# Prologue of a four-stage attention kernel: queries computed once and repeated by transfers, weight scaling moved beside the last batch, maxima spread through an identity column

### What does this kernel compute?

```python
x = x + L0_xattn(layernorm(x), ctx, ctx)    # 16 heads of 8, x (16, 56, 128), ctx (16, 1500, 128)
x = x + L0_ffn(layernorm(x))                # 128 -> 384 -> 128, quantized
x = x + L1_xattn(layernorm(x), ctx)         # 3 slot iterations with a GRU
x = x + L1_ffn(layernorm(x))                # 8 experts, 128 -> 512 -> 128

# L0_xattn: q = xq @ Wq.T + bq, k = xk @ Wk.T + bk, v = xv @ Wv.T + bv
#   softmax(q k / sqrt(8)) v per head, then @ Wo.T
# L0_ffn:
def act_qdq(x):                              # one scale for the whole tensor
    scale = max(max(abs(x)) / 32767, 1e-12)
    return clip(round(x / scale), -32768, 32767) * scale
# weights: each block of 32 is rounded to 4 bits by its own scale, max(abs) / 7
x = act_qdq(x); up = act_qdq(x @ w_up.T); gate = act_qdq(x @ w_gate.T)
sig = fixed_qdq_u16(sigmoid(gate)); gate = act_qdq(gate * sig)
o = act_qdq(gate * up); return o @ w_down.T
```

### Which lines change?

- The queries are no longer multiplied again in four groups with threefold columns: the one result, its fp16 high part and a new low part, is copied to the three row blocks of `q_rep` by twelve transfers, eight on ScalarE's queue and four on SyncE's.
- GpSimd stacks batch 0's queries ahead of batch 1's split; ScalarE copies batch 1's context later.
- Batch 2's queries and split come ahead of the row squares of batches 0 and 1; inside the batches the squares follow one batch later. SyncE issues batch 1's key stack ahead of the rows of batch 1.
- w0 is loaded into `w0T`, scaled and rounded beside batch 15, turned in place after it.
- Each global maximum is spread by a matmul with a broadcast column and the identity, one for each partial maximum; up and gate take three maxima of 896 columns, not six of 448.
- The down product waits for each half of the rounding, and filler matmuls go from 5 to 2 and from 9 to 5.

```diff
...
@@ -151,9 +149,9 @@
         normed = early[:, 0:T]
-        w0 = early[:, T:T + 3 * FFN0].rearrange("p (m i) -> p m i", m=3)
-        w0_blocks = early[:, T:T + 3 * FFN0].rearrange("p (k i) -> p k i", i=WBLOCK)
-        wq_rep = early[:, 2048:2048 + 3 * 128].rearrange("p (g r) -> p g r", g=GROUPS)
+        q_lo = early[:, T:T + T // 2].bitcast(F16)
+        w0 = w0T[:].rearrange("p (m k) i -> p m (k i)", m=3)
+        w0_blocks = w0T[:].rearrange("p k (b i) -> p (k b) i", i=WBLOCK)
         wqT, wkT, wvT = (early[:, 2432 + 128 * i:2432 + 128 * (i + 1)] for i in range(3))
...
@@ -357,6 +353,7 @@
+        AMAX_PARTS = (1, F0, F0, F0, 2)
         PROJ = (MAXB + 1, MISC)
@@ -412,8 +409,8 @@
         k_list = [(wkT, "wkT"), (wvT, "wvT"), (bias_qkv[:], "bias_qkv")]
-        param_list = [(wqT, "wqT"), (head_mask[:], "head_mask"), (wq_rep, "wq_rep"), (bq_rep[:], "bq_rep"),
-                      (slot_mask[:], "slot_mask"), (block_mask[:], "block_mask"), (ident32[:], "ident"), (w0, "w0"), (ones[:], "ones"), (woT[:], "woT")]
+        param_list = [(wqT, "wqT"), (head_mask[:], "head_mask"), 
+                      (slot_mask[:], "slot_mask"), (block_mask[:], "block_mask"), (ident32[:], "ident"), (w0, "w0"), (woT[:], "woT")]
         param_list += [(t[3 * GR:STACK_ROWS].rearrange("p g c -> p (g c)"), "shift_rows") for t in kstack]
@@ -451,15 +448,21 @@
                 stack(b, p)
-                if isinstance(b, int) and b == 0:
-                    load_rows(1)
-                load_rows(b + 2)
-            turn(0, 0)
-            turn(1, 1)
+                load_rows(b + 1)
+            sp.wait_ge(q_lo_done, 2)
+            for g in range(GROUPS):
+                sp.dma_start(q_rep[2 * GR:3 * GR, g, :], q_lo[GR * g:GR * (g + 1), :]).then_inc(q_rep_loaded, 16)
+            stack(0, 0)
+            load(2, 0)
+            load(3, 1)
+            stack(1, 1)
+            load_rows(1)
+            load_rows(2)
             sp.dma_start(pick_sum[:], dram["pick_sum"]).then_inc(picks_loaded, 16)
             stack(14, 0)
+            load_rows(15)
             stack(15, 1)
@@ -469,6 +472,7 @@
             sp.wait_ge(x1_done, 4)
+            sp.wait_ge(w0_rounded, 1)
             for dst, name in later_list:
@@ -536,32 +540,33 @@
             split(0, 0)
-            split(1, 1)
             pool.wait_ge(params, PARAMS)
             plain_queries(0, 0)
-            pool.wait_ge(w0_step, 3)
-            nc.gpsimd.tensor_tensor(w0_blocks, w0_blocks, blocks(w0_inv), ALU.mult).then_inc(w0_divided, 1)
-            pool.wait_ge(q_hi_done, 2 + 2 * GROUPS)
-            pool.wait_ge(q_lo_done, 2 * GROUPS)
+            pool.wait_ge(q_rep_loaded, 16 * 3 * GROUPS)
             stacked_queries(0, 0)
-            pool.wait_ge(w0_step, 4)
-            nc.gpsimd.tensor_tensor(w0_blocks, w0_blocks, blocks(w0_scale), ALU.mult).then_inc(w0_rounded, 1)
+            split(1, 1)
             plain_queries(1, 1)
-            row_squares(0)
-            row_squares(1)
                 plain_queries(b + 2, p)
-                row_squares(b + 2)
-            turn(0, 0)
+                row_squares(b + 1)
+            stacked_queries(1, 1)
+            split(2, 0)
+            plain_queries(2, 0)
+            row_squares(0)
+            row_squares(1)
             turn(1, 1)
             stacked_queries(15, 1)
+            row_squares(15)
+            pool.wait_ge(w0_step, 3)
+            nc.gpsimd.tensor_tensor(w0_blocks, w0_blocks, blocks(w0_inv), ALU.mult).then_inc(w0_divided, 1)
+            pool.wait_ge(w0_step, 4)
+            nc.gpsimd.tensor_tensor(w0_blocks, w0_blocks, blocks(w0_scale), ALU.mult).then_inc(w0_rounded, 1)
@@ -657,35 +662,31 @@
-            for b in range(2):
+            def context_high(b):
                 act.wait_ge(ctx_loaded[b], 16)
                 nc.scalar.copy(ctx_hi[:, b, :], ctx32[:]).then_inc(ctx_split_hi, 1)
-                if b == 0:
-                    act.wait_ge(ready, 3)
-                    layernorm_sd(0)
-                    act.wait_ge(constants, 1)
-                    k_high(0, 0, 0)
-                    k_high(0, 0, 1)
-            act.wait_ge(params, PARAMS)
+            context_high(0)
+            act.wait_ge(ready, 3)
+            layernorm_sd(0)
+            act.wait_ge(constants, 1)
+            k_high(0, 0, 0)
+            k_high(0, 0, 1)
             for i in range(2):
                                      bias=bias_qkv[:, 0:1]).then_inc(q_hi_done, 1)
-            for i in range(2 * GROUPS):
-                act.wait_ge(q_ready, i + 3)
-                g, h = i // 2, i % 2
-                nc.scalar.activation(q_rep[:, g, bass.ts(h, HALF)], ps[0:3 * GR, (2 + i) % 4, 0:HALF], ACT.Identity,
-                                     bias=bq_rep[:, g:g + 1]).then_inc(q_hi_done, 1)
             k_high(0, 0, 2)
+            act.wait_ge(q_hi_done, 2)
+            for r in range(2):
+                for g in range(GROUPS):
+                    nc.scalar.dma_start(q_rep[GR * r:GR * (r + 1), g, :], q_hi[GR * g:GR * (g + 1), :]).then_inc(q_rep_loaded, 16)
+            context_high(1)
             for c in range(NCH):
                     load_table(ACT.Exp)
-                if c == 8:
-                    act.wait_ge(w0_turned, 3)
-                    nc.scalar.copy(w0T[:].rearrange("p (k m) i -> p k (m i)", k=3), ps[:, 0:3, 0:3 * 128]).then_inc(w0_done, 1)
@@ -717,6 +718,9 @@
             load_table(ACT.Sigmoid)
+            act.wait_ge(w0_turned, 1)
+            nc.scalar.copy(w0T[:].rearrange("p (k m) i -> p k (m i)", k=3), ps[:, 0:3, 0:3 * 128]).then_inc(w0_done, 1)
@@ -752,8 +756,9 @@
             act.wait_ge(unit_done, 2)
-            magic_added(gate[:, last, :], q_unit[:, 4:5])
-            magic_removed(gate[:, last, :], out_rounded)
+            for h in range(2):
+                magic_added(gate[:, last, bass.ts(h, HALF)], q_unit[:, 4:5])
+                magic_removed(gate[:, last, bass.ts(h, HALF)], out_rounded)
@@ -915,23 +920,13 @@
+            for i in range(2):
+                dve.wait_ge(q_hi_done, i + 1)
+                nc.vector.scalar_tensor_tensor(out=q_lo[:, bass.ts(i, HALF)], in0=ps[:, i, 0:HALF], scalar=bias_qkv[:, 0:1],
+                                               in1=q_hi[:, bass.ts(i, HALF)], op0=ALU.add, op1=ALU.subtract).then_inc(q_lo_done, 1)
+            k_low(0, 0, 2)
             dve.wait_ge(params, PARAMS)
             nc.vector.tensor_copy(ident[:], ident32[:]).then_inc(ready, 1)
-            step(nc.vector.tensor_reduce(w0_scale[:], w0_blocks, AX.X, ALU.max, apply_absolute_value=True), w0_step, 1)
-            step(nc.vector.tensor_scalar(w0_scale[:], w0_scale[:], 1.0 / 7.0, 1e-12, ALU.mult, ALU.max), w0_step, 2)
-            nc.vector.reciprocal(w0_inv[:], w0_scale[:]).then_inc(w0_step, 1)
-            for i in range(2 * GROUPS):
-                g, h = i // 2, i % 2
-                dve.wait_ge(q_hi_done, i + 3)
-                rows = slice(2 * GR, 3 * GR)
-                dst = q_rep[rows, g, bass.ts(h, HALF)]
-                nc.vector.scalar_tensor_tensor(out=dst, in0=ps[rows, (2 + i) % 4, 0:HALF], scalar=bq_rep[rows, g:g + 1],
-                                               in1=dst, op0=ALU.add, op1=ALU.subtract).then_inc(q_lo_done, 1)
-            k_low(0, 0, 2)
-            dve.wait_ge(w0_divided, 1)
-            nc.vector.tensor_scalar(w0, w0, MAGIC, MAGIC, ALU.add, ALU.subtract).then_inc(w0_step, 1)
             for c in range(NCH):
@@ -1004,8 +999,13 @@
             evacuate_output(BATCH - 2)
+            step(nc.vector.tensor_reduce(w0_scale[:], w0_blocks, AX.X, ALU.max, apply_absolute_value=True), w0_step, 1)
+            step(nc.vector.tensor_scalar(w0_scale[:], w0_scale[:], 1.0 / 7.0, 1e-12, ALU.mult, ALU.max), w0_step, 2)
+            nc.vector.reciprocal(w0_inv[:], w0_scale[:]).then_inc(w0_step, 1)
             gathered_attention()
             late_attention(0)
+            dve.wait_ge(w0_divided, 1)
+            nc.vector.tensor_scalar(w0, w0, MAGIC, MAGIC, ALU.add, ALU.subtract).then_inc(w0_step, 1)
             for h in range(2):
@@ -1059,13 +1059,10 @@
-            def scale_of(k, parts):
-                if parts > 1:
-                    chain(nc.vector.reduce_max(amax[:, k:k + 1], amax_part[:, k, 0:parts], AX.X))
-                nc.vector.tensor_scalar(amax_diag[:], ident32[:], (amax if parts > 1 else amax_part[:, :, 0])[:, k:k + 1], None, ALU.mult).then_inc(amax_diag_done, 1)
+            def scale_of(k):
                 dve.wait_ge(amax_spread, k + 1)
-                chain(nc.vector.reduce_max(amax_all[:, k:k + 1], ps[:, 7, 0:128], AX.X))
+                chain(nc.vector.reduce_max(amax_all[:, k:k + 1], ps[:, 7, 0:128 * AMAX_PARTS[k]], AX.X))
                 if k < 3:
@@ -1086,16 +1083,16 @@
             def part_max(k, i, t):
-                chain(nc.vector.tensor_reduce(amax_part[:, k, i:i + 1], t, AX.X, ALU.max, apply_absolute_value=True))
```

(70 more changed lines are left out.)

### What did one profiled run look like?

The page is one execution under the profiler, slowest core; times in us unless marked ns, Lnnn a source line. Parts: engine busy times, 40 slices in busy tenths (PEclk is TensorE's granted clock), DMA queues, the critical chain, the costliest instruction groups (busy, mean ns, idle before and its releaser), DMA issues.

```text
span 816.8 us, 23803 instructions
## 1 busy us (share of the span) xinstructions
PE 691.3 (85%) x8887; PEld 493.4 (60%) x8887; DVE 588.2 (72%) x1092; ACT 537.6 (66%) x1164; POOL 436.6 (53%) x476
## 2 busy tenths in 40 slices
PE   4787999999999999997824678888788875999997
PEld 2255777777777777775512468887777862444443
DVE  4965788788888887886786667778777755566663
ACT  3355677776777777766362599899988962455554
POOL 1859577777777777710000034766656520466664
PEclk9789999999999999999776978999888995899999
DMA  6315544444444444230400504432540531112100
GB/s 197 110 40 164 152 126 133 131 129 131 130 130 130 132 129 132 78 66 14 185 0 1 234 2 157 175 141 85 216 173 2 185 129 38 40 40 78 40 0 23
DMA packets 26543, 85.73 MB, mean 105 GB/s; under 512 B 5780, under 2 KB 7316, under 8 KB 26468
## 3 DMA queue, kind: packets, MB, share of 16 engines
q1 hardware_dynamic: 26472, 84.77, 32.7%
HBM read 65.46 MB, written 0.46 MB: 81 GB/s over the span
## 4 chain that ended last, share of the span: by engine, by line
PE 46%; DVE 17%; POOL 16%; issue 8%; ACT 7%; SPq 3%; DMA 2%; POOLq 0%; DVEq 0%; ACTq 0%
POOL ctx_lo L614 8%; PE ps L1352 8%; PE ps L1369 7%; PE ps L1383 7%; PE ps L1339 4%; PE ps L1616 3%; ACT c_prob L779 3%; PE ps L1328 2%; PE ps L1600 2%; PE ps L1388 2%; SPq L439 2%; DVE ps L1173 2%; DVE tile_max L865 1%; DVE amax_part L1089 1%; ACT w0T L779 1%
## 5 line engine op out<-in xcount | busy, mean ns | idle before, releaser
L865 DVE TENSOR_REDUCE tile_max<-ps 128x1 f32<-128x500 f32 x336 | 215.1, 675 | 51.3 <-PE ps L1352 50.4
L640 ACT ACTIVATE probs<-ps 125x896 f32<-125x896 f32 x192 | 175.3, 916 | 95.2 <-PE ps L1369 94.4
L1352 PE MATMUL ps<-k_hi,qdiag 128*128 128x500 f16 x336 | 130.9, 392 | 6.9 <-DVE tile_max L865 5.7
L779 ACT ACTIVATE c_prob<-ps,c_bias,row_scale 125x56 f32<-125x56 f32 x384 | 116.4, 475 | 6.8 <-DVE c_bias L1176 6.8
L614 POOL TENSOR_TENSOR ctx_lo<-ctx_hi,ctx_lo 128x448 f16<-128x448 f32 x64 | 72.1, 1128 | 72.5 <-ACT ctx_lo L823 72.5
L1369 PE MATMUL ps<-qstack,kstack 98*125 98x224 f16 x768 | 107.2, 263 | 0.4
L578 POOL TENSOR_TENSOR c_prob<-c_prob,c_weight 125x672 f32<-125x672 f32 x32 | 42.0, 1313 | 118.3 <-DVE c_weight L1190 118.3
L1369 PEld LDWEIGHTS ps<-qstack,kstack 98*125 98x125 f16 x768 | 86.6, 137 | 21.4 <-ACT probs L640 3.3
L1600 PE MATMUL ps<-query_hi,ctx_hi 128*128 128x56 f16 x576 | 55.8, 194 | 34.5 <-ACT c_prob L779 24.8
L1383 PE MATMUL ps<-probs,v_aug 125*32 125x168 f32 x1536 | 75.4, 314 | 3.3 <-ACT probs L640 2.5
L1656 PE MATMUL ps<-ctx_lo 128*128 128x448 f16 x192 | 68.9, 359 | 6.7 <-DVE ctx_hi L1287 3.0
(11 more groups left out here) (268 smaller groups left out, 1728.2 us busy)
## 6 DMA issues: line engine op xcount, KB each, us to landing
row_tiles<-in_ctx_rows_wide SPq DMA_DIRECT2D x40, 774.0 KB, 5.6
ctx<-in_ctxT SPq DMA_DIRECT2D x16, 750.0 KB, 5.3
rows_in<-in_ctx_rows SPq DMA_DIRECT2D x16, 750.0 KB
kstack<-k_hi SPq DMA_DIRECT2D x128, 93.8 KB, 2.7
kstack<-k_lo SPq DMA_DIRECT2D x64, 93.8 KB, 2.7
ctx_hi<-in_wg SPq DMA_DIRECT2D x8, 256.0 KB, 2.6
ctx_hi<-in_wu SPq DMA_DIRECT2D x8, 256.0 KB, 3.0
ctx_hi<-in_wd SPq DMA_DIRECT2D x8, 256.0 KB, 3.4
```

The costliest lines, as they stand in the source:

```text
L640: nc.scalar.activation(probs[c % RING_P][0:CH, :].rearrange("p (k w) -> p k w", k=2), score_tile(c)[0:CH], ACT.Exp, scale=float(HD) ** -0. ...
L779: last = nc.scalar.activation(c_prob[n % PROBS][:, c, :], ps[0:CH, 2 * (n % 2) + c // 6, bass.ts(c % 6, TOK)], ACT.Exp, bias=c_bias[n % 2] ...
L865: nc.vector.reduce_max(tile_max[:, u % MAXT, u // MAXT:u // MAXT + 1], ps[:, MAXB + (u + p) % 2, 0:KCOLS], AX.X).then_inc(max_done, 1)
L1352: nc.tensor.matmul(ps[:, MAXB + (u + p) % 2, 0:KCOLS], qdiag[p][:, bass.ts(t, 128)], k_hi[p][:, bass.ts(j, KCOLS)], start=True, stop=True) ...
```

### What were the times without the change?

| | |
|---|---|
| median of 3 executions | 819.0 us |
| profiled execution: own time, span | 818.75 us, 816.8 us |
| PE, DVE, ACT, POOL busy, share of the span | 85%, 72%, 66%, 53% |
| PE busy, granted clock, 30 to 60 us | 23.00 of 30.00 us, 0.72 |
| PE busy, granted clock, 104 to 128 us | 23.62 of 24.00 us, 1.00 |
| PE busy, granted clock, 420 to 440 us | 1.05 of 20.00 us, 0.50 |
| longest wait of DVE, 22 to 84 us | key remainder behind the key stack's transfer, 4.8 us |
| GpSimd, turn of one batch at 60 us: stacked queries, split, mask product, squares | 2.11, 4.47, 1.69, 7.68 us |

### What was expected?

A prologue of short steps was taken to bound the kernel until batch 0's first scores, then TensorE in the batches. Gains of 8 + 1.5 + 1 less 0.5 made 10 us, so 809.0 us, range 803 to 814.5.

### Did it help?

Run time went down by 0.85%.

The changed kernel takes 813.14 us (median of 7, 809.81 to 815.35) where the kernel before takes 819.01 us (817.55 to 821.12): a ratio of 0.9915, 95% interval 0.9898 to 0.9931. That is 5.9 us between the medians and some 7 us by the ratio. The profiled execution took 809.81 us, with a span of 808.0 us.

The account below looks back on a forecast made before the run.

Parts of the forecast that it names:

- First maximum at about 24, first scores near 46, 8 us gained: Prologue: with w0 and six query remainders off DVE, batch 0's maxima and scores come earlier, 8 us gained.
- The same stall, one batch later: Batch 2's key stack lands 45 us after first scores, wanted near 38: about batch 1's old 4.8 us DVE wait again.
- Shorter chains for the five scales: Feed-forward block: identity-column maxima save a small reduction and diagonal per scale; with fewer, longer maxima about 1.5 us gained.
- an earlier down product: Feed-forward block: down product starts after half the rounding instead of nine filler matmuls (3.73 us), gaining about 1 us.
- are already at the low clock: Feed-forward block: the down product's 4.52 us already run at the low clock, so it has little to lose.
- 0.5 us lost beside batch 15: Beside batch 15: the w0 rounding (1.15 us) delays the residual, 0.5 us lost.
- The way to slower: Late GpSimd squares stall batches 2 and 3 (6 us each extra), w0 holds the tail 2 us: 823 us; slower 0.04.

### Why was the prediction right in its direction, with a gain too high by 3 us?

The forecast was 809.0 us, 10 us faster, within 803 to 814.5; the kernel took 813.1 us, some 7 us faster by the ratio (0.9915).

**The main cause.** The first scores of batch 0 no longer wait for w0 and for six further query remainders on DVE: its first exponential moved from 54.87 to 43.78 us, 11.1 us, of which up to 1.1 us are an earlier landing of the very first transfer. Of these 11.1 us, 4.1 us are left when batch 3 begins (122.28 to 118.19), because the old wait was not removed but moved from batch 1 to batch 2 and lengthened: 4.8 us before, 10.1 us in the profiled execution, 7.5 to 8.3 us in the other profiles with the new order and all rows. In two of these, which begin batch 0 about as early (44.98 and 43.69 us), 5.3 and 5.6 us are left. With the rows of batch 1 almost left out the wait was gone and the kernel took 802.1 us; with the new order alone the old kernel became slower, 822.5 against 819.4 us; with w0 put back ahead of the maxima the changed one took 816.4 us. The feed-forward part has a small share at most: put alone into the old kernel it gave a ratio of 0.9980, 1.6 us, but the changed kernel without it was as fast as with it (812.4 and 813.1 us, ratios 0.9909 and 0.9915). The runs do not tell these two apart.

**First maximum at about 24, first scores near 46, 8 us gained: right in kind, low in size.** The first maximum came at 23.31 us. From it to the first exponential the time also shrank, from 23.2 to 20.5 us (31.70 to 54.87, 23.31 to 43.78), where the forecast took off 1.5 us for turning w0 and then rounded the sum of 9.2 down to 8; it was 11.1. The profiles of two other kernels with the same start had the first maximum at 22.44 and 24.57 us, so a part of this is scatter.

**The same stall, one batch later: right, undersized.** The forecast set the stack's landing at 45 us after the first scores against a need at 38, a loss of 7 and thus 2 more than before. Counted in the same way, from the first scores at 43.19 us, the stack landed at 49.3 us against a need at 39.3, a loss of 10. Two terms were too small: batch 1's stack was issued by 57.0 us, 13.9 us after the first scores and not 12.3, and batch 2's stack needed 4.78 us to land, not 2.2. The second term is largely this execution's: in four other profiles with the new order and all rows the wait was 7.5 to 8.3 us, and the landing took 2.1 to 2.9 us. The forecast also left out that TensorE, idle for 10 us, comes back at half its clock (0.50 from 93 to 98 us), which made batch 2 1.6 us longer (22.10 against 20.53 us). The forecast let the wait cost nothing on balance and kept its 8 us. In the profile the new wait and the slow batch, less the old wait, took 7 of the 11.1 us, so that 4.1 were left: 3.9 us less than forecast, though the start had 3.1 us in hand.

**Shorter chains for the five scales, 1.5 us, and an earlier down product, 1 us: right as chains, wrong in one step.** The block took 2.66 us less in the profiled execution, for 2.5 forecast, and 1.3 to 1.5 us less in the three other profiles with five fillers. The step that failed is that the down product's 4.52 us "are already at the low clock", so that nothing could be lost by cutting the filler matmuls ahead of it. They were at the full clock. In these two windows of the kernel before (length; busy time of PE, PEld, DVE, ACT, POOL; granted clock; DMA share; GB/s) the first, at 0.50, holds the nine fillers up to 444.27 us, and the second, at 1.00, the product:

```profile
439.00:444.00 5.00, 4.26 (x11) 1.80 (x12) 3.75 (x9) 2.35 (x3) 0.00 (x0) 0.50 0.00 0
444.00:449.20 5.20, 4.78 (x13) 2.19 (x12) 1.07 (x2) 1.31 (x2) 0.00 (x0) 1.00 0.01 3
```

At a granted clock of 0.62 the same product took 7.69 us. With five fillers it took 4.76, 7.69, 7.69 and 7.03 us in four profiles; with nine 4.52, 5.18, 4.77 and 5.15 us. Nine put back into the changed kernel gave 809.0 us, ratio 0.9867. That this gain is the product's clock is not shown, as the block took 84.52 us in that kernel's one profile, against 82.70 to 84.10 us with five.

**0.5 us lost beside batch 15: not seen where it was expected.** w0's scales (1.34, 0.18 and 0.38 us) fit on DVE ahead of the gathered sums, and the rounding took 0.75 us. From the division by the sums to the centring of x it was 13.11 us before and after (374.44 to 387.55, 370.76 to 383.87). Ahead of it, from batch 14's first exponential to the division, it was 25.39 us before and 25.89 after, but the other profiles scatter more than this: 24.3 to 24.9 us with w0 scaled early, 24.6 to 26.4 with it scaled late. A loss of 0.5 us is neither shown nor ruled out.

**The way to slower** was a stall at batch 3 as well. It did not come: the batches from 3 to 13 take 20.4 to 20.8 us in both kernels.

### What carries over to other kernels?

A wait that hangs on one engine's order of work moves with it: write the chain from the new start to the next batch that needs its result, transfers in the same queue included, before counting a removed stall as gained. Filler matmuls ahead of a product are to be judged by the granted clock in the window of the product itself, over several executions, and together with the stretches around it: where the product lost 2.9 us, the stretch ahead of it was 1.5 us shorter.

### What did the runs show of the hardware?

- The clock at one short product was worth 2.9 us: 4.76 us at a granted clock of 1.00, 7.69 us at 0.62, the same instructions. Ahead of it, with five filler matmuls, TensorE had been busy for 3.26 of 5.40 us in the first case and for 3.23 of 5.30 us in the second, at the low clock in both (0.51 and 0.50); with nine, in the kernel before, for 4.26 of 5.00 us at 0.50. With nine the clock in the product was 0.86 to 1.00 in four profiles; with five it was 1.00 in one and 0.61 to 0.68 in three. The Trainium skill's "TensorE: Matmul & The Clock Gate", section "What's actually happening", ties the gate to recent activity; how often five and nine fillers were followed by the full clock is what the runs here show.
- The last transfer of a key stack, 93.8 KB, took 2.1 to 2.2 us to land in four profiles, 2.9 us in one and 4.8 us in another (at the first stack that DVE had to wait for). DVE's wait for it followed: in the new order 7.5 to 7.6 us where it landed in 2.1 to 2.2, 8.3 where in 2.9 and 10.1 where in 4.8. What sets the landing was not tried. The first transfer of the program that the chain waits for took 3.8 to 5.4 us over six profiles.
